# Products of a recurrent step on four 32-column tiles of the array instead of two 64-column tiles

## The chip, the cores and the metric

One core of one Trainium2 chip runs the whole program. The metric is the device time of one execution in microseconds (us); the time before is the median of three runs. The profile is of one execution, taken by the hardware profiler.

## What is computed

The reference is a small vision tower: patches are embedded to 576 tokens of 256 features (16 images of 36 tokens), and four blocks follow, each an attention-like part and a feed-forward part, with a layer norm ahead of each part. All of it is in 32-bit floats. The change is in the first block's attention-like part, a recurrent network over the 36 tokens of each image:

```
xb = jnp.einsum('bsd,ed->sbe', x, B)

def step(h, xb_t):
    h = jnp.tanh(h @ A.T + xb_t)
    y = h @ C.T
    return (h, y)
h0 = jnp.zeros((batch, d), dtype=x.dtype)
_, ys = jax.lax.scan(step, h0, xb)
out = jnp.transpose(ys, (1, 0, 2)) + x
```

After it come a layer norm, the residual and the other parts (a switch feed-forward of 8 experts, a state-space scan, more experts, and so on), which the change does not touch.

## The kernel before

Every engine has its own program, written out by hand, and they meet at semaphores. The state h is kept transposed: 256 features are two halves of 128 partitions, and the 16 images are columns. `h_z[:, k, t % 2, :]` holds half k of the state after step t: 16 columns of data, and beyond them zeros. `wrnn_s[:, 0, k, :]` holds the weights A, half k of the input.

Ahead of the loop, TensorE computes the contribution of the input for all 36 tokens into four banks of PSUM (banks 4 and 5 for even tokens, 6 and 7 for odd ones; one bank for each half of the output). Token t has its 16 columns at 16 * (t // 2) of its bank. The recurrent step t then adds its products onto those columns, with the accumulate flag, so that PSUM holds h @ A.T + xb_t. The products stream more than the 16 columns; the others are zeros and add nothing.

One step t, from 1 to 35, on TensorE (`rnn_step`, lines 763 to 781):
- wait for `rnn_h0` (half 0 of the state of step t-1 is written), then `product(0, 0)` and `product(1, 0)`: half 0 of the input into output halves 0 and 1
- wait for `rnn_h1`, then `product(0, 1)`, which raises `rnn_z0`, and `product(1, 1)`, which raises `rnn_z1`
- products of zeros (the tile `warm`, bfloat16) into bank 0, whose result nobody reads

`product(m, k)` makes output half m from input half k as two matmuls, one for each 64 columns of the weights: each goes to its own column tile of the array (PSUM partitions 0 to 63 and 64 to 127). A matmul of 32-bit floats is compiled to two loads of weights and two products, and the trace shows each: 8 matmuls of a step are 16 records of loads and 16 of products. All matmuls are issued at line 489, the helper `mm`.

ScalarE (lines 1174 to 1181) waits for `rnn_z0`, takes tanh of 16 columns of bank 4 or 6 into half 0 of `h_z` and raises `rnn_h0`; then the same for half 1. Ahead of both it waits for `rnn_kept` to be t-1. VectorE (lines 1784 to 1787) waits for both halves of a step, copies them into `HN`, the transposed state of all tokens, and raises `rnn_kept`. After the loop TensorE waits for the last `rnn_kept` and makes y = h @ C.T for all tokens (`token_products`).

SyncE issues all transfers of weights in an order of its own; those of the first experts' weights are issued at 41 to 43 us, while the loop runs. The program of each engine is itself fetched by transfers of an instruction queue.

Of the kernel before, what the change touches and what calls it, by code (L numbers as in the profile page):

```python
# [28 lines left out]
TT = 128  # L29
# [72 lines left out]
def tower(nc, patches, w_tok, w_rnn, w_moe0, b2_moe0, w_in, w_x, w_dt, w_out, w_l1, be2_l1, w_up, w_gates, w_down,  # L102
# [3 lines left out]
    with ctx:  # L106
        def sb(name, shape, dt=F32):
            return ctx.enter_context(nc.sbuf_tensor(name, shape, dt))
# [3 lines left out]
        def sem(name):  # L112
            if name not in sems:
                sems[name] = ctx.enter_context(nc.semaphore(name))
            return sems[name]


        PS = ctx.enter_context(nc.psum_tensor("PS", [128, 8, 512], F32))
# [4 lines left out]
        def TM(j, n=1):  # L123
            return PS[0:TILE_N[j], 4 + j // 2, (j % 2) * D:(j % 2 + n) * D]
# [29 lines left out]
        warm = sb("warm", [128, 512], BF16)  # L154
# [8 lines left out]
        wrnn_s = sb("wrnn_s", [128, 3, KD, D])  # L163
# [323 lines left out]
        def _(pe):  # L487
            def mm(out_, l, r, start=True, stop=True):
                return nc.tensor.matmul(out_, l, r, start=start, stop=stop, skip_group_check=True)  # L489
# [243 lines left out]
            def tsl(j):  # L733
                return slice(TT * j, TT * j + TILE_N[j])

            def hsl(h):
                return slice(TH * h, TH * (h + 1))
# [4 lines left out]
            for k in range(PATCH_K):  # L742
                pe.wait_ge(sem(f"ld_patch{k}"), 32)
                for j in range(NT - 1):
                    last = mm(TM(j), patch_s[:, k, tsl(j)], wtok_s[:, k, :], k == 0 and j % 2 == 0, k == PATCH_K - 1)
# [11 lines left out]
            for m in range(KD):  # L757
                for lh in range(2):
                    for k in range(KD):
                        xv = XT[:, k, 0:T].rearrange("p (b l) -> p l b", l=L)[:, lh:L:2, :]  # L760
                        last = mm(PS[:, 4 + 2 * lh + m, 0:TH], wrnn_s[:, 1, k, 128 * m:128 * (m + 1)], xv, k == 0, False)
            last.then_inc(sem("rnn_x"), 1)
            def rnn_step(t):

                def product(m, k, width=TT // 2):

                    at = NB * (t // 2)
                    for c in range(2):
                        last = mm(PS[64 * c:64 * (c + 1), 4 + 2 * (t % 2) + m, at:at + width],
                                  wrnn_s[:, 0, k, 128 * m + 64 * c:128 * m + 64 * (c + 1)],  # L770
                                  h_z[:, k, (t - 1) % 2, 0:width], False, False)
                    return last

                pe.wait_ge(sem("rnn_h0"), t)
                product(0, 0)
                product(1, 0)
                pe.wait_ge(sem("rnn_h1"), t)
                product(0, 1).then_inc(sem("rnn_z0"), 1)
                product(1, 1).then_inc(sem("rnn_z1"), 1)
                for c in range(2):  # L780
                    mm(PS[64 * c:64 * (c + 1), 0, 0:256], warm[:, 0:64], warm[:, 0:256])

            idle_products(2, 0)
            pe.wait_ge(sem("h_zero"), 1)
            for t in range(1, L):
                rnn_step(t)
# [68 lines left out]
            with pe.Fori(0, NS // 2) as i:  # L855
                for n in range(2):
                    pe.wait_ge(sem("hc_done"), 2 * i + (n + 3))
                    for d, ts, acc in Y_PARTS:
                        last = mm(acc, ident[:, :], hC[:, n, d, ts], False, False)
# [134 lines left out]
            for k in range(KI):  # L994
                pe.wait_ge(sem("h2_ready"), k + 1)
                for j in range(NT):
                    last = mm(TM(j), df[:, k, tsl(j)], wdn_s[:, k, :], False, k == KI - 1)
# [19 lines left out]
            for h in range(2):  # L1017
                for v in range(2):
                    for k in range(KD):
                        last = mm(PS[:, 2 * h + v, 0:TH], wlru_s[:, v, 128 * k:128 * (k + 1)], XT[:, k, hsl(h)],  # L1020
                                  k == 0, k == KD - 1)
# [1194 lines left out]
```

## Time and profile before

| | |
|---|---|
| median of 3 runs | 823.95 us (820.52 to 826.12) |
| the profiled execution | 827.89 us |
| its span, first to last instruction | 826.0 us |
| mean granted clock of TensorE, as a share of 2.4 GHz | 0.989 |
| TensorE products, busy | 742.0 us (90%) |
| TensorE weight loads, busy | 577.5 us (70%) |
| VectorE, ScalarE, GpSimd, busy | 350.0, 254.0, 133.3 us |

Busy shares are means over stages with different limits, so what a change in one stage is worth is read from that stage. The ends of products are modelled: a product's duration holds the time that it takes to pass through the array, and successive products overlap.

### The profile page before, as it was taken

Reading aid. Unit: us, or ns where it says so; the run is one execution under the profiler, and the core shown is the slowest. Engines: PE = TensorE matmul, PEld = TensorE weight load, DVE = VectorE, ACT = ScalarE, POOL = GpSimd, SP = SyncE. Lnnn points to the kernel's source line nnn. Section 1 sums busy time; section 2 is a strip of 40 time slices with the busy share of each in tenths; the row PEclk is TensorE's granted clock in tenths of the full one; section 3 lists DMA queues with packets and bytes.
Section 4 is the critical chain, followed back from the end, with each engine's and each line's share of the span. In section 5 each row is a group of like instructions: output and inputs, shape, how many; then the busy total and the mean of one; then the engine's idle time right before and its main releaser. Section 6 shows DMA issues by size and latency. Waiting matters only on the chain.

```text
span 826.0 us, 13258 instructions
## 1 busy us (share of the span) xinstructions
PE 742.0 (90%) x4752; PEld 577.5 (70%) x4752; DVE 350.0 (42%) x992; ACT 254.0 (31%) x596; POOL 133.3 (16%) x100
## 2 busy tenths in 40 slices
PE   8988899999865798989989799999989999999995
PEld 6565688996533356765655589889965558989984
DVE  3227530004899775667586411111137622111113
ACT  1223344442633413643772122212210212122210
POOL 2000200002099700131130400000040040000004
PEclk9999999999999999999999989999999999999997
DMA  8950018985456130000006329889930525889842
GB/s 315 365 218 1 20 36 293 325 299 194 139 133 152 43 115 1 0 1 0 1 1 274 120 77 321 284 302 314 337 114 1 216 71 191 298 304 319 315 156 87
DMA packets 39414, 139.46 MB, mean 169 GB/s; under 512 B 5712, under 2 KB 20368, under 8 KB 27984
## 3 DMA queue, kind: packets, MB, share of 16 engines
q1 hardware_dynamic: 37136, 133.06, 46.2%
q0 software_dynamic: 2240, 5.90, 2.3%
q8 instruction: 23, 0.38, 0.2%
q14 instruction: 15, 0.12, 0.0%
HBM read 127.58 MB, written 11.35 MB: 168 GB/s over the span
## 4 chain that ended last, share of the span: by engine, by line
PE 57%; DVE 15%; issue 10%; DMA 7%; ACT 4%; another core or an unknown queue 3%; POOL 2%; SPq 0%; DVEq 0%; ACTq 0%; POOLq 0%
PE PS L489 54%; DVE arena L1901 5%; DMA arena<-x_slots 3%; DMA arena<-w_moe 2%; PE PS L547 1%; PE PS L512 1%; DVE stats L1493 1%; ACT arena L1181 1%; DVE stats L1486 1%; POOL arena L1438 1%; DVE arena L2026 1%; DMA arena<-w_tok 1%; POOL arena L1425 1%; DMA arena<-bc_scratch 1%
## 5 line engine op out<-in xcount | busy, mean ns | idle before, releaser
L489 PE MATMUL PS<-arena 128*128 128x128 f32 (+2 forms) x2454 | 369.3, 310 | 14.1 <-DVE arena L2029 3.1
L489 PEld LDWEIGHTS PS<-arena 128*128 128x128 f32 x2454 | 325.6, 191 | 45.3 <-issue 10.9
L1694 DVE TENSOR_TENSOR arena<-arena,PS 128x384 f32<-128x384 f32 (+1 forms) x62 | 30.2, 487 | 209.7 <-ACT arena L1106 203.6
L489 PE MATMUL PS<-warm 128*128 128x512 bf16 (+2 forms) x441 | 98.3, 356 | 4.6 <-DVE rs L1477 3.3
L1106 ACT ACTIVATE arena<-PS 128x384 f32<-128x384 f32 x62 | 30.4, 490 | 168.1 <-PE PS L489 159.7
L1412 POOL DMA_INDIRECT arena<-y_slots,posu x25 | 23.8, 952 | 350.7 <-DMA y_slots<-arena 344.0
L489 PEld LDWEIGHTS PS<-warm 128*128 128x128 bf16 (+1 forms) x441 | 39.4, 101 | 46.5 <-DVE rs L1477 6.5
L1425 POOL TENSOR_TENSOR arena<-arena 128x1152 f32<-128x1152 f32 x16 | 56.3, 3520 | 34.0 <-DVE arena L1901 34.0
L489 PE MATMUL PS<-arena,ident 128*128 128x512 f32 (+1 forms) x128 | 38.0, 440 | 22.0 <-POOL arena L1425 22.0
L1399 POOL DMA_INDIRECT x_slots<-XH,posu x25 | 24.2, 967 | 173.4 <-DVE posu L1646 166.6
L1706 DVE SCALAR_TENSOR_TENSOR H<-arena,wgt,H 128x256 f32<-128x256 f32 (+1 forms) x25 | 12.0, 480 | 87.1 <-DMA arena<-y_slots,posu 86.6
L489 PEld LDWEIGHTS PS<-arena,ident 128*128 128x128 f32 x128 | 20.5, 190 | 39.8 <-POOL arena L1425 24.5
L1901 DVE TENSOR_TENSOR_SCAN arena<-PS,arena 128x576 f32<-128x576 f32 x32 | 41.5, 1339 | 0.1
L1241 ACT ACTIVATE PS<-arena 128x560 f32<-128x560 f32 x32 | 23.3, 731 | 36.0 <-DVE arena L1901 36.0
L1054 ACT ACTIVATE dev<-rs 128x5 f32<-128x5 f32 x19 | 4.1, 216 | 94.2 <-DVE rs L1477 94.2
L1111 ACT ACTIVATE arena<-PS,arena 128x128 f32<-128x128 f32 x80 | 22.8, 368 | 32.8 <-PE PS L489 32.8
L1119 ACT ACTIVATE arena<-PS 128x256 f32<-128x256 f32 x43 | 16.5, 383 | 39.9 <-PE PS L489 36.0
L489 PE MATMUL PS<-arena,wrnn_s 128*64 128x64 f32 x560 | 24.0, 228 | 3.9
L489 PEld LDWEIGHTS PS<-arena,wrnn_s 128*64 128x64 f32 x560 | 19.2, 137 | 11.7 <-ACT arena L1181 11.2
L1433 POOL TENSOR_TENSOR arena<-arena,rowv 128x512 f32<-128x512 f32 (+1 forms) x12 | 13.6, 1159 | 76.6 <-ACT arena L1288 76.6
L489 PE MATMUL PS<-XT,wx 128*128 128x384 f32 (+1 forms) x96 | 25.3, 408 | 0.5 <-ACT arena L1119 0.5
L489 PE MATMUL PS<-arena,wx 128*128 128x128 f32 (+2 forms) x80 | 18.7, 371 | 5.0 <-DVE arena L1675 4.4
(286 smaller groups left out, 847.9 us busy)
## 6 DMA issues: line engine op xcount, KB each, us to landing
arena<-w_moe SPq DMA_DIRECT2D x31, 1152.0 KB, 5.7
arena<-w_moe SPq DMA_DIRECT2D x31, 1024.0 KB, 6.2
arena<-w_moe SPq DMA_DIRECT2D x20, 1026.0 KB, 5.4
arena<-bc_scratch SPq DMA_DIRECT2D x32, 288.0 KB, 3.8
arena<-x_slots SPq DMA_DIRECT2D x41, 128.0 KB, 2.8
y_slots<-arena SPq DMA_DIRECT2D x40, 128.0 KB, 2.2
wx<-w_sh SPq DMA_DIRECT2D x1, 2176.0 KB, 16.2
wsh<-w_moe SPq DMA_DIRECT2D x1, 2052.0 KB, 16.1
```

The lines of the kernel that those rows point to most:

```text
L489: return nc.tensor.matmul(out_, l, r, start=start, stop=stop, skip_group_check=True)
L1106: nc.scalar.activation(sg_s[x][:, 0:3 * SB], PS[:, 2 * x, 0:3 * SB], ACT.Silu)\
L1111: last = nc.scalar.activation(hid_b[x][:, SB * c:SB * (c + 1)], PS[:, 2 * x, SB * c:SB * (c + 1)], ACT.Silu, bias=weights_of(name, b, p)[: ...
L1119: nc.scalar.activation(y_s[p], PS[:, 4 + p, 0:D], ACT.Copy).then_inc(sem("y_sb"), 1)
L1241: nc.scalar.activation(inner(dA[d]), inner(dl[:, d, :]), ACT.Exp, scale=A_s[:, d, bass.ds(n, 1)])\
L1399: pool.indirect_dma_start(x_slots, bass.IndirectOffsetOnAxis(ap=posu[0:TILE_N[j], k, j:j + 1], axis=0), tile(XH, j), None).then_inc(sem("s ...
L1412: pool.indirect_dma_start(Yg[0:TILE_N[j], k, j * D:(j + 1) * D], None, y_slots[0:SB * NBLK[name], :], bass.IndirectOffsetOnAxis(ap=posu[0: ...
L1425: nc.gpsimd.tensor_tensor(hC[:, n % 2, :, :], hs_[:, n % 2, :, :], bcC[:, n:n + 1, :].to_broadcast([128, KD, T]), ALU.mult)\
L1433: nc.gpsimd.tensor_tensor(u, u, row("g2", D, e)[0:TILE_N[j], None, :].to_broadcast([TILE_N[j], n, D]), ALU.mult)\
L1694: ins = v.tensor_tensor(hid_b[x][:, 0:full], sg_s[x][:, 0:full], PS[:, 2 * x + 1, 0:full], ALU.mult)
L1706: link(v.scalar_tensor_tensor(tile(H, j), Yg[0:TILE_N[j], k, j * D:(j + 1) * D], wgt[0:TILE_N[j], k, j:j + 1], tile(H, j), ALU.mult, ALU.add))
L1901: v.tensor_tensor_scan(hs_[:, n % 2, d], dA[d], dBx[:, n % 2, d], 0.0, ALU.mult, ALU.add)\
```

## The change

`product` makes four matmuls on column tiles of 32 (PSUM partitions 0 to 31, 32 to 63, 64 to 95 and 96 to 127), each with 32 columns of the weights, and streams 32 columns of `h_z` where it streamed 64. The products of zeros at the end of a step go to four tiles of 32 columns as well, with 256 columns streamed, as before; there are four of them instead of two. Waits and signals are the same, and so is the order of the calls.

```
-                def product(m, k, width=TT // 2):
+                def product(m, k, width=TT // 4):
 
                     at = NB * (t // 2)
-                    for c in range(2):
-                        last = mm(PS[64 * c:64 * (c + 1), 4 + 2 * (t % 2) + m, at:at + width],
-                                  wrnn_s[:, 0, k, 128 * m + 64 * c:128 * m + 64 * (c + 1)],
+                    for c in range(4):
+                        last = mm(PS[32 * c:32 * (c + 1), 4 + 2 * (t % 2) + m, at:at + width],
+                                  wrnn_s[:, 0, k, 128 * m + 32 * c:128 * m + 32 * (c + 1)],
                                   h_z[:, k, (t - 1) % 2, 0:width], False, False)
                     return last
...
-                for c in range(2):
-                    mm(PS[64 * c:64 * (c + 1), 0, 0:256], warm[:, 0:64], warm[:, 0:256])
+                for c in range(4):
+                    mm(PS[32 * c:32 * (c + 1), 0, 0:256], warm[:, 0:32], warm[:, 0:256])
```

## Rows read from the trace of the kernel before

**Rows 1.** Busy time by stretch: us, busy (instructions) by engine, TensorE clock, DMA share, GB/s.

```profile
core 0: us, PE busy (x) PEld busy (x) DVE busy (x) ACT busy (x) POOL busy (x), PEclk, DMA share, GB/s
33.30:64.90 31.60, 27.68 (x631) 20.32 (x630) 6.90 (x35) 8.83 (x69) 0.00 (x0) 1.00 0.60 214
57.00:62.00 5.00, 4.41 (x104) 3.33 (x106) 1.18 (x6) 1.32 (x11) 0.00 (x0) 1.00 0.01 3
62.00:67.00 5.00, 4.15 (x73) 3.14 (x68) 2.05 (x12) 2.52 (x11) 0.00 (x0) 1.00 0.02 3
67.00:72.00 5.00, 4.31 (x27) 3.29 (x26) 4.70 (x14) 1.55 (x3) 0.00 (x0) 1.00 0.00 0
72.00:82.00 10.00, 9.15 (x46) 5.52 (x44) 8.94 (x37) 2.15 (x6) 0.00 (x0) 1.00 0.00 0
82.00:92.00 10.00, 7.41 (x49) 4.91 (x49) 5.04 (x32) 3.71 (x9) 0.00 (x0) 1.00 0.00 1
```

**Rows 2.** Chain of waits through one step: start us, us, what.

```profile
45.16 0.59 PE PS L489 x12
45.75 0.02 issue
45.77 0.02 ACTq L1179
45.79 0.04 issue
45.83 0.19 ACT arena L1181
46.02 0.04 issue
```

**Rows 3.** Timeline of steps 1, 2, 14 and 35: start us, us, what [idle before].

```profile
33.34 0.19 PEld L489 LDWEIGHTS PS<-arena,wrnn_s 128*64 128x64 f32 x3 [0.46 <-issue]
...
34.22 0.55 PEld L489 LDWEIGHTS PS<-arena,wrnn_s 128*64 128x64 f32 x16 [0.26 <-ACT arena L1181]
...
44.92 0.26 ACT L1181 ACTIVATE arena<-PS 128x16 f32<-128x16 f32 x2 [0.65 <-PE PS L489]
45.16 0.55 PEld L489 LDWEIGHTS PS<-arena,wrnn_s 128*64 128x64 f32 x16 [0.33 <-ACT arena L1181]
45.16 0.69 PE L489 MATMUL PS<-arena,wrnn_s 128*64 128x64 f32 x16
45.28 0.20 DVE L1787 COPY arena<-arena 128x32 f32<-128x32 f32 x1 [0.71 <-ACT arena L1181]
...
45.67 0.28 PE L489 MATMUL PS<-warm 128*64 128x256 bf16 x2
...
64.14 0.18 ACT L1181 ACTIVATE arena<-PS 128x16 f32<-128x16 f32 x1
64.30 0.55 PEld L489 LDWEIGHTS PS<-arena,wrnn_s 128*64 128x64 f32 x16 [0.33 <-ACT arena L1181]
```

**Rows 4.** Groups by form, 33.3 to 65 us: xcount | busy us, mean ns | idle before.

```profile
L489 PE MATMUL PS<-arena,wrnn_s 128*64 128x64 f32 x560 | 24.0, 228 | 3.9
L489 PEld LDWEIGHTS PS<-arena,wrnn_s 128*64 128x64 f32 x560 | 19.2, 137 | 11.7 <-ACT arena L1181 11.2 <-issue 0.5
L489 PE MATMUL PS<-warm 128*64 128x256 bf16 x70 | 9.8, 273 | 0.0
```

**Rows 5.** Timeline, the first 0.03 us of step 14.

```profile
45.16 0.14 PEld L489 LDWEIGHTS PS<-arena,wrnn_s 128*64 128x64 f32 x2 [0.33 <-ACT arena L1181]
45.16 0.28 PE L489 MATMUL PS<-arena,wrnn_s 128*64 128x64 f32 x2
```

**Rows 6.** Timeline, loads of 128 columns with products of 32.

```profile
73.00 0.97 PE L489 MATMUL PS<-wx_s,YT 128*128 128x32 f32 x8
73.00 0.86 PEld L489 LDWEIGHTS PS<-wx_s,YT 128*128 128x128 f32 x7
```

**Rows 7.** Timeline, two 64-column tiles with products of 128.

```profile
16.86 1.02 PEld L489 LDWEIGHTS PS<-arena 128*64 128x64 f32 x18
```

**Rows 8.** Timeline, two products of 40 columns.

```profile
452.60 0.31 PE L489 MATMUL PS<-mks,tri 128*128 128x40 f32 x2
```

**Rows 9.** Groups by form, 485 to 600 us (full clock).

```profile
L489 PE MATMUL PS<-arena 128*128 128x128 f32 x641 | 76.5, 275 | 1.1 <-DMA arena<-w_moe 1.1
L489 PE MATMUL PS<-arena 128*128 128x256 f32 x170 | 41.5, 380 | 0.0
...
L489 PEld LDWEIGHTS PS<-arena 128*128 128x128 f32 x810 | 102.7, 192 | 5.1 <-issue 1.5
```

**Rows 10.** DMA queues, 33.3 to 65 us: packets, MB, share of 16 engines.

```profile
q8 instruction: 5, 0.08, 1.1%
```

**Rows 11.** Groups by form, 470 to 482 us (low clock).

```profile
L489 PEld LDWEIGHTS PS<-arena,wsh 128*128 128x128 f32 x4 | 1.1, 325 | 5.5 <-DVE arena L1675 5.5
```

**Rows 12.** Busy time by stretch, columns as in rows 1.

```profile
255.00:260.00 5.00, 2.43 (x9) 1.28 (x8) 4.97 (x5) 2.10 (x3) 4.71 (x2) 1.00 0.67 168
...
275.00:280.00 5.00, 2.38 (x8) 1.28 (x8) 4.89 (x4) 2.19 (x3) 4.74 (x2) 1.00 0.01 5
...
470.00:475.00 5.00, 1.20 (x4) 1.21 (x5) 0.35 (x1) 0.33 (x1) 0.91 (x1) 0.77 0.32 92
475.00:480.00 5.00, 5.00 (x23) 4.02 (x22) 1.99 (x6) 1.22 (x4) 0.00 (x0) 0.54 0.01 2
```

## The prediction

> **What bounds the kernel now.** I read the views from the whole to one step. The table by stage comes first: the loop of the recurrent network, which is all that the change touches, takes 31.6 of 826 us, at a granted clock of 1.00 [rows 1]. So a change of 1% of the kernel (8.2 us, about what a measurement here can tell from none) would need a quarter of this loop.
>
> The chain of waits inside the loop shows what one step is: TensorE for 0.59 us (12 product records), then ScalarE's tanh for 0.19, and hand-overs of 0.02 to 0.04 between them, and then TensorE again [rows 2]. The chain leaves TensorE after 12 of the step's 16 records, because tanh of half 0 needs only the first three of the four calls of `product`: (0,0), (1,0) and (0,1). The fourth, (1,1), and the warm products lie beside tanh. The steps are even: the loads of the second step begin at 34.22 and those of the 35th at 64.30 [rows 3], 33 steps of 0.911. Nothing else feeds the loop; the only wait of the load queue that isn't tanh is 0.5 us ahead of the first step [rows 3, 4].
>
> Inside a step the reader should see two things. The 16 weight loads take 0.55 us [rows 3] at 137 ns each [rows 4], and the first two stand inside 0.14 us together [rows 5]: the two column tiles run side by side, and 16 loads are 8 rounds. The second tile starts about 7 ns behind the first: the two warm products, 273 ns each [rows 4], take 0.28 together [rows 3]. The pitch of a round is (550 - 137 - 7) / 7 = 58 ns. The products keep the same pitch (0.69 us for 16, the last 222 to 228 long).
>
> **What the change does to a round.** What sets 58 ns? Loads of 128 columns with products of only 32 columns: 7 loads of 192 ns in 0.86 us, a pitch of 111 ns [rows 6]. Loads of 64 columns with products of 128: 18 loads of 137 ns, two tiles, in 1.02 us, a pitch of 110 ns [rows 7]. So a round takes the longer of load and stream, each about 0.83 ns a column beyond a few ns; with 64 and 64 both give 58. At 32 and 32, by the loads (111 to 58 over 64 columns) it is 58 - 26.5 = 31.5, by the streams (110 to 58) 32. I take 31.5, as all three rows lie on one line. The bounds are 28 (the few fixed ns gone as well) and 58 (no gain; a rival below).
>
> A 32-column product could have a floor of its own. The shortest products of the trace, 40 columns, start (310 - 276) = 34 ns apart, two of 276 ns in 0.31 us [rows 8], which is what 0.83 a column gives: no floor down to 40, and 32 is the next size down.
> The Trainium skill (TensorEngine Tiling (Array Packing), Instruction Overhead) says that each matmul carries some 60 cycles, that one of free size 1 takes as long as one of 60, and that a tiling factor should not be taken from a dimension that is already small. By that rule the round would be that of 60 columns, 3 ns less than now, and the kernel would gain 0.3 us where my sum gains 6. The two 40-column products speak against it.
>
> **The sum, step by step.** From the first load of a step to the end of the record that raises `rnn_z0`:
> - Six intervals (the first load, then five rounds) stand ahead of the last of the 12 records; each is 26.5 shorter: 6 x 26.5 = 159 ns gained. There are 24 records now, but on four tiles, so still six rounds.
> - The record that raises `rnn_z0` is on the fourth tile instead of the second: two more offsets of 7 ns: 13 lost. Four tiles at 7 ns are 27 ns, inside a round of 31.5: the offsets just fit.
> - That record itself is shorter by 32 columns. Products of 128 and 256 columns take 275 and 380 ns [rows 9], 0.82 a column: 26 gained (at least 0).
> Net 172 ns of 0.911 us, with tanh and the hand-overs as they are: a step of 0.739. 35 steps: 6.0 us.
>
> What keeps these edits from costing:
> - `rnn_h1`. Tanh of half 1 ends about 80 ns after half 0 (the pair takes 0.26, one 0.18 [rows 3]). Until TensorE needs it, product(0,0) and product(1,0) run: four rounds, about 228 ns now, about 120 after. 40 ns of cover stay; were they gone, each ns lacking would cost 35 ns, and behind the waiting load stand half of the step's products. Half 1's own end moves the same way: `rnn_z1` comes two rounds after `rnn_z0` (63 ns instead of 116), ahead of the time when ScalarE is free of half 0 (80 ns), so ScalarE sets it, as now.
> - Warm products. Four of 256 columns instead of two. The two now take 0.28 at 273 each [rows 3, 4], so they too run side by side; four add 14 ns. Even one after another they would take 4 x 105 ns (256 columns at half of 0.82, one pass instead of two). After the change the last round ends some 0.30 us into the step, and the next begins at 0.74: 0.44 is enough for either. If not, the excess would fall on every step.
> - More instructions: 16 records of loads and 16 of products a step more, and 4 of the warm ones. Fetching the program shows as 5 transfers of the instruction queue in the loop [rows 10]; there may be twice as many in less time. The steps of now run at 0.911 through all five, so I count nothing; at worst ten stalls of 0.5 us (the only such wait in the loop [rows 4]) would eat 5 of the 6 us.
> - What follows. The loop ends 6 us earlier. From 57 to 92 us the DMA engines are idle (share 0.00 to 0.02 [rows 1]), so no transfer of the next stages is late: the expert weights landed before 57. What starts after the loop (projection, statistics) depends on the loop alone, and moves with it. The whole gain reaches the end.
> - `rnn_kept`, for which tanh of step t waits, is given by VectorE's copy of step t-2: 0.20 us long, starting 0.10 after the second tanh ends [rows 3], well inside two steps of 0.74.
>
> **How it stands to the median.** The profiled execution took 827.89 us, 1.9 of them outside its span; less 6.0 it would take 821.9. The median shown is 823.95, and 823.95 - 6.0 = 817.9, which I give.
>
> **Rivals.**
> 1. Loads or streams of only two tiles run at once, or a short product has a floor: rounds of four tiles take 58 as before. Then only the last record is shorter, less its offset: 13 ns a step, 0.5 us: 823.5. For it: no row shows more than two column tiles at work. Against it: with two, loads and products of both tiles overlap with nothing lost (the pitch of two tiles is on the line of the single-tile rows). Chance 0.13.
> 2. Slower: starts have a common pace whatever the tile. The path to `rnn_z0` holds 24 product starts instead of 12. With a pace of p ns a start, it takes about 28 + 23 p + 196 (first load, starts, last record) against 571 ns now (0.59 less the release). It costs nothing up to 7.9 (four in 31.5), is even at 15, and at the mean pitch of today's records, 29 (two in 58), a step is 320 ns longer: 11.2 us, 835.1. For it: 29 ns a start is the densest that any stretch of the loop shows over several rounds. Against it: starts inside a pair are 7 ns apart [rows 5], and the pair's pitch doubles when the columns double [rows 7], so tiles and not starts set it. Chance 0.07.
> The Trainium skill (TensorE: Matmul & The Clock Gate, Wait — 56ns, not 53.3ns?) says that start-to-start of matmuls never drops below about 25 ns, however small they are. By an estimate from that page the step would be 28 + 575 + 196 = 799 instead of 571 to `rnn_z0`, and the kernel 832. The pair inside 0.14 us disagrees where the two products are on different tiles.
> 3. The clock falls to 1.2 GHz in the loop. Products and loads would occupy 8 x 31.5 + 107 = 359 of 739 ns (49%), where they now occupy 8 x 58 + 107 = 571 of 911 (63%). Where the clock was low, loads of 128 columns took 325 ns [rows 11] against 192 [rows 9], 1.7 times as much: the new path of 399 ns would take 678, 107 more than now: 3.7 us, 827.7. For it: the clock fell after a stretch in which TensorE was busy for 1.20 of 5 us [rows 12]. Against it: it held 1.00 where busy was 2.38 and 2.43 of 5 [rows 12], a share like the new one. Chance 0.06.
>
> **How the numbers follow.** Forecast 0.72; the rest (0.02) is for stalls of the program's fetch. The forecast's own spread: rounds of 28 to 34, offsets and last record give 5.0 to 7.0 us, and the three runs of before lie 820.5 to 826.1 apart, so the median itself is good to about 2 us: 815 to 820.5. That holds about 0.7; rival 1 brings the range up to 824.5. Below 815.7 (faster by over 1%) lies only the tail of the forecast with a favourable median: 0.18. Above 832.2 lies the worse half of rival 2: 0.04. The rest, 0.78, is within 1%.
>
> **What would show it.** Right: load and product records of 128x32 with 32 columns, 1120 each, the products about 196 ns; 32 loads of a step in about 0.38 us; the first four loads within 0.03 us of each other; steps of 0.74; the loop from 33.3 to about 59; ScalarE's wait per step 0.65 down to 0.48; the clock at 1.00. Rival 1: pairs of starts, 32 loads in 0.55. Rival 2: even starts, no rounds to be seen, and a step over 0.91. Rival 3: a clock under 1.00 in the stretch. The prediction is wrong if the offsets of four tiles don't fit a round, if `rnn_h1` becomes the wait in the middle of the step, or if the loop shortens and a later wait grows by as much.

## The result: 1.2% slower, and the profile after

| | before | after |
|---|---|---|
| median of 10 runs each | 824.34 us (820.52 to 830.24) | 834.28 us (829.13 to 838.43) |
| after / before | | 1.0123, interval 1.0089 to 1.0157 |
| the profiled execution, its span | 827.89 us, 826.0 | 841.54 us, 839.7 |
| from the first tanh of the recurrence to the last | 33.0 to 65.1: 32.1 us | 32.9 to 74.3: 41.4 us |
| mean granted clock | 0.989 | 0.977 |

The forecast was 817.9 us and its range ended at 824.5. The kernel became 9.9 us slower by the medians. The recurrence, which I expected to be 6.0 us shorter, is 9.3 us longer, and that is the loss: what follows the loop starts later by as much. (The two profiled executions lie 13.7 us apart. What follows the last tanh took 752 to 766 us in the eleven profiled executions of this document, though only one of the kernels changes anything there; so single executions differ by more than the effect.)

The page of the changed kernel, head and queue part:

```profile
span 839.7 us, 14518 instructions
...
PE 743.1 (88%) x5382; PEld 575.7 (69%) x5382; DVE 350.0 (42%) x992; ACT 254.6 (30%) x596; POOL 133.3 (16%) x100
...
q8 instruction: 28, 0.46, 0.2%
```

TensorE has 630 more products and 630 more loads, 1260 records in all, and the queue that fetches the program moved 28 packets, 0.46 MB, where it moved 23 and 0.38 before. 0.08 MB over 1260 records is about 64 bytes a record, and a packet of 16 KB is then 256 records.

The load queue's timeline after the weights have landed answers to [rows 3] (start us, us, what, idle before and what ended it):

```profile
57.84 0.35 PEld L489 LDWEIGHTS PS<-arena,wrnn_s 128*32 128x32 f32 x32 [0.38 <-ACT arena L1181]
...
63.10 0.30 PEld L489 LDWEIGHTS PS<-arena,wrnn_s 128*32 128x32 f32 x26 [0.44 <-issue]
63.29 0.12 PEld L489 LDWEIGHTS PS<-warm 128*32 128x32 bf16 x3
63.32 0.11 PEld L489 LDWEIGHTS PS<-arena,wrnn_s 128*32 128x32 f32 x1
63.35 0.10 PEld L489 LDWEIGHTS PS<-warm 128*32 128x32 bf16 x1
63.82 0.35 PEld L489 LDWEIGHTS PS<-arena,wrnn_s 128*32 128x32 f32 x32 [0.37 <-ACT arena L1181]
64.06 0.14 PEld L489 LDWEIGHTS PS<-warm 128*32 128x32 bf16 x4
64.58 0.35 PEld L489 LDWEIGHTS PS<-arena,wrnn_s 128*32 128x32 f32 x32 [0.38 <-ACT arena L1181]
64.83 0.14 PEld L489 LDWEIGHTS PS<-warm 128*32 128x32 bf16 x4
65.35 0.30 PEld L489 LDWEIGHTS PS<-arena,wrnn_s 128*32 128x32 f32 x25 [0.38 <-ACT arena L1181]
66.56 0.12 PEld L489 LDWEIGHTS PS<-arena,wrnn_s 128*32 128x32 f32 x4 [0.92 <-issue]
```

Read it twice. First, an undisturbed step: 32 loads in 0.35 us, and the next step begins 0.76 us later (63.82, 64.58, 65.35), where it was 0.911. The array does nearly what I said. Second, the two waits put down to "issue". They stand in the middle of a step, where no semaphore is waited for. Count the loads from 63.10 to the stall that ends at 66.56: 26+3+1+1, 36, 36, 25, which is 128; with as many products, 256 records. The other stalls of the loop, at 40.02, 46.23, 52.71, 59.64, 70.02 and 74.03, lie on the same grid of 256 records (between 52.71 and 59.64 there are 512, one boundary having passed unnoticed). TensorE runs out of program at the end of each packet, that is, of each transfer of the instruction queue.

The trace's records of the transfers bear it out. Each packet of the loop, and the end of the stall behind it, in us:

| packet starts | takes | stall ends |
|---|---|---|
| 37.62 | 0.88 | 40.02 |
| 43.89 | 0.94 | 46.23 |
| 50.35 | 0.93 | 52.71 |
| 53.83 | 0.92 | (no stall) |
| 57.31 | 1.14 | 59.64 |
| 60.77 | 1.00 | 63.10 |
| 64.25 | 0.95 | 66.56 |
| 67.59 | 0.93 | 70.02 |
| 71.06 | 1.39 | 74.03 |

Each stall ends 2.3 to 2.4 us after a packet's start (the last one 3.0); in the runs below, all 13 stalls inside the loop end 2.2 to 2.6 us after one. The packet without a stall started 2.3 us ahead of its boundary, just in time. A packet takes about as long beside the transfers of weights as without them. What differs is when it starts: 3.9 and 4.1 us after the end of the stall before it while the weights come in, 1.0 to 1.2 us with the DMA engines idle.

The chain of waits through a whole step and a stalled one, answering to [rows 2]:

```profile
57.84 0.45 PE PS L489 x24
58.29 0.02 issue
58.31 0.02 ACTq L1179
58.33 0.04 issue
58.37 0.19 ACT arena L1181
...
58.61 0.38 PE PS L489 x21
58.99 0.65 issue
59.64 0.27 PE PS L489 x6
```

0.45 us stands for the 0.59 of before; then the next step loses 0.65 with only three products missing until tanh could go.

Who waited for what from 33 to 75 us (us in total, times, longest):

```profile
PEld PS L489 <- issue: 13.2, 9, 3.5
PEld PS L489 <- ACT arena L1181: 12.1, 33, 0.4
```

Before, the wait on "issue" was 0.5 us, once [rows 4]. And the table by stretch, columns as in [rows 1]:

```profile
33.00:40.00 7.00, 4.00 (x231) 2.52 (x229) 1.39 (x7) 1.75 (x14) 0.00 (x0) 1.00 1.05 359
40.00:43.40 3.40, 3.28 (x128) 2.05 (x128) 0.59 (x3) 0.89 (x8) 0.00 (x0) 0.50 1.01 333
43.40:46.20 2.80, 0.06 (x1) 0.00 (x0) 0.20 (x1) 0.14 (x2) 0.00 (x0) 0.99 1.02 419
...
49.10:52.70 3.60, 0.28 (x17) 0.15 (x11) 0.13 (x1) 0.00 (x0) 0.00 (x0) 0.50 0.65 236
52.70:57.00 4.30, 4.13 (x163) 2.57 (x163) 0.79 (x4) 1.19 (x10) 0.00 (x0) 0.50 0.03 8
57.00:74.00 17.00, 10.53 (x608) 6.92 (x605) 3.37 (x17) 4.52 (x35) 0.00 (x0) 1.00 0.02 5
```

While the transfers of weights fill the DMA engines (share 1.05 to 0.65), the stalls are 2.05, 3.10 and 3.46 us long and 6.2 and 6.5 us apart: 256 records per 6.3 us, 40 a us. Later, with the DMA engines idle (0.02), they are 0.44 to 1.46, and 3.46 apart (the last two 4.01): 74 records a us. A step of 0.765 us holds 72 records, 94 a us. Before it held 36 in 0.911, 40 a us: no more than the slower of the two paces. The clock stood at 0.50 from 40.0 to 43.4 and from 46.9 to 57.0, each time behind a stall of 2 to 3 us, and steps there take 0.91.

The sum closes, though a stall delays its step by up to 0.2 us more or 0.4 less than it lasts: stalls 13.2 - 0.5 = 12.7 more; about eleven steps at the low clock, 0.15 each, 1.6 more; 35 steps shorter by 0.911 - 0.765 = 0.146, 5.1 less: +9.2, against +9.3 seen.

### The profile page after: what moved, and what is told of

Its sections match the earlier page's. It is cut to its first block, busy times and chain, and to the rows that moved or that the text cites. A ratio compares the mean times of both kernels' runs of the same rounds, so it can differ in the third digit from the quotient of the medians.

```text
span 839.7 us, 14518 instructions
## 1 busy us (share of the span) xinstructions
PE 743.1 (88%) x5382; PEld 575.7 (69%) x5382; DVE 350.0 (42%) x992; ACT 254.6 (30%) x596; POOL 133.3 (16%) x100
## 4 chain that ended last, share of the span: by engine, by line
PE 56%; DVE 14%; issue 11%; DMA 9%; ACT 4%; POOL 3%; another core or an unknown queue 2%; SPq 1%; DVEq 0%; POOLq 0%; ACTq 0%
PE PS L489 52%; DMA arena<-x_slots 4%; DVE arena L1901 3%; DMA arena<-w_moe 2%; DMA arena<-bc_scratch 2%; POOL arena L1425 1%; PE PS L547 1%; PE PS L512 1%; DVE stats L1493 1%; DVE stats L1486 1%; POOL arena L1438 1%; DVE arena L2026 1%; DMA arena<-w_tok 1%; ACT arena L1181 1%
## 5 line engine op out<-in xcount | busy, mean ns | idle before, releaser
L489 PE MATMUL PS<-warm 128*128 128x512 bf16 (+2 forms) x511 | 101.7, 358 | 8.6 <-DVE rs L1477 4.5
L1901 DVE TENSOR_TENSOR_SCAN arena<-PS,arena 128x576 f32<-128x576 f32 x32 | 41.6, 1340 | 0.0
L489 PE MATMUL PS<-arena,wrnn_s 128*32 128x32 f32 x1120 | 20.1, 213 | 13.4 <-issue 8.9
L489 PEld LDWEIGHTS PS<-arena,wrnn_s 128*32 128x32 f32 x1120 | 15.2, 124 | 22.2 <-ACT arena L1181 12.1
L1787 DVE COPY arena<-arena 128x32 f32<-128x32 f32 x36 | 7.1, 198 | 43.8 <-ACT arena L1181 43.8
```

The lines of the kernel that those rows point to most:

```text
L1901: v.tensor_tensor_scan(hs_[:, n % 2, d], dA[d], dBx[:, n % 2, d], 0.0, ALU.mult, ALU.add)\
```

## The experiments

The theory (F): TensorE's program arrives slower than four tiles consume it; the stalls and, after them, the clock are the whole loss, and the array's gain is real. Its rivals: the transfers of weights alone cause it (and the rest is the clock), the doubled warm products do (W), or four tiles are themselves slow (T). A loop written as a hardware loop on TensorE should need no new program after its first turn, and serves as the test of F. The expectations put the loop at 31.9 us before and 39.9 changed, counted between other ends than in the table, which has 32.1 and 41.4 from the first tanh to the last.

| kernel | median us | ratio to before, interval | first to last tanh, us |
|---|---|---|---|
| before (its profiled execution) | | 1 | 32.1 |
| after | 834.28 | 1.0123 (1.0089 to 1.0157) | 41.4 |
| tiles of before, ten more small products | 831.97 | 1.0043 (1.0011 to 1.0076) | 35.6 |
| after, weights sent after the loop | 831.79 | 1.0040 (1.0001 to 1.0079) | 34.0 |
| hardware loop, 32-column tiles | 824.74 | 0.9951 (0.9917 to 0.9985) | 29.3 |
| hardware loop, 64-column tiles | 827.18 | 0.9976 (0.9945 to 1.0006) | 34.1 |
| after, no warm products | 834.18 | 1.0098 (1.0064 to 1.0132) | 36.7 |
| before, warm products on four tiles | 825.32 | 0.9978 (0.9945 to 1.0011) | 32.2 |
| hardware loop, step 1 in place | 823.47 | 0.9963 (0.9928 to 0.9998) | 28.4 |
| the same, four steps to a turn | 824.46 | 0.9964 (0.9932 to 0.9996) | 30.6 |
| the best, all of it computed | 820.62 | 0.9922 (0.9893 to 0.9950) | 28.5 |

Each group of runs has its own runs of the kernel before beside it (medians 829.30, 827.13 and 826.99), so kernels are compared by ratio, or by the span of tanhs in the profile.

**More records, nothing else.** The kernel before, with 12 warm products of 64 columns in place of two of 256: 56 records a step instead of 36, while its products keep their tiles.

```
-                for c in range(2):
-                    mm(PS[64 * c:64 * (c + 1), 0, 0:256], warm[:, 0:64], warm[:, 0:256])
+                for c in range(12):
+                    mm(PS[64 * (c % 2):64 * (c % 2 + 1), 0, 0:64], warm[:, 0:64], warm[:, 0:64])
```

> The kernel before (two tiles of 64 columns, 64 columns streamed); only the two warm products of 256 columns at the end of a step are made twelve of 64 columns, six on each tile, so that a step has 56 load and product records instead of 36, in time in which TensorE waits anyway. Theory F (TensorE's program is fetched too slowly: the stalls come from the number of instructions per us): stalls of 1 us and more while the weight transfers run (33 to 57 us), none or short ones after, the loop 3 to 8 us longer than the 31.9 of before. Theory T (the four tiles or the denser starts are themselves slow): the loop stays within 0.3 us of 31.9, no wait over 0.5 us in it.

Its load queue, a stretch of the timeline and its waits in two stretches, 33 to 57 and 57 to 67 us:

```profile
50.23 0.25 PEld L489 LDWEIGHTS PS<-arena,wrnn_s 128*64 128x64 f32 x6 [1.56 <-issue]
...
PEld PS L489 <- issue: 3.6, 2, 2.1
...
PEld PS L489 <- ACT arena L1181: 0.6, 4, 0.2
```

The recurrence grew by 3.5 us, and two stalls of 3.6 us in all make it, both while the weights load; from 57 on there is none. The clock stayed at 1.00, so this is the fetch without the clock. 56 records in 0.91 us are 61 a us: more than the 40 beside the transfers, less than the 74 without. The first stall began only at 48.7, after more than 15 us at this pace beside the transfers, so a short stretch without stalls does not show that its pace can be kept up.

**The transfers moved away.** The changed kernel, with SyncE's clearing of slots and the expert weights behind the loop.

```
             sp.wait_ge(sem("pool_const"), 2)
+            sp.wait_ge(sem("rnn_kept"), L)
```

> The changed kernel; SyncE starts the zeroing of the slots and the first experts' weights only when the recurrent loop is over. Theory F: the stalls of 2.2 to 3.6 us vanish, since no transfer stands in the way of the program's; those of 0.5 to 0.9 us every three to four steps stay, as the program is still consumed faster than one fetch after another brings it; the clock stays at 1.00; the loop takes about 34 us instead of 39.9. Theory T: the loop stays at 39 to 40 us with the same waits.

Waits of the load queue from 32.9 to 75 us (the added line moves line numbers by one), and two stretches:

```profile
PEld PS L490 <- issue: 5.3, 9, 1.2
...
33.00:44.10 11.10, 7.89 (x477) 5.26 (x480) 2.59 (x13) 3.38 (x26) 0.00 (x0) 0.99 0.03 8
44.10:57.50 13.40, 12.06 (x468) 7.47 (x468) 2.56 (x13) 3.33 (x26) 0.00 (x0) 0.50 0.02 6
```

With the DMA engines idle (0.03, 0.02) the stalls of 2 to 3.5 us are gone, and nine waits of up to 1.2 remain, seven of them inside the loop. So transfers lengthen a stall but don't cause it. One expectation missed: the clock still fell to 0.50 for 13.4 us. One stall, of 1.21 us until 41.6, preceded that here, and stalls of 0.86 and 0.57 us a second fall at 64.4, while in the changed kernel five stalls of 0.44 to 1.46 us from 57 to 74 us left it at 1.00. The recurrence stays 1.9 us longer than before, at 34.0: 4.5 more of stalls inside the loop, about 2.2 for fifteen steps at the low clock and 5.1 gained make 1.6 of it.

**The loop as a hardware loop.** TensorE's steps 2 to 35 become 17 turns of two steps. Every turn runs the same code, here with fixed columns, so every step adds onto column 320 of its bank, into which VectorE copies the input's part two steps ahead; products of zeros clear these columns first. The same loop with the tiles of before is the control.

```
-            for t in range(1, L):
-                rnn_step(t)
+            rnn_step(1, 1)
+            with pe.Fori(1, L // 2) as i:
+                rnn_step(2 * i, 0)
+                rnn_step(2 * i + 1, 1)
...
+                pe.wait_ge(sem("rnn_kept"), 1 if isinstance(t, int) else t - 1)
...
+            def x_in(t):
+                return v.tensor_copy(PS[:, 4 + 2 * (t % 2):6 + 2 * (t % 2), 320:320 + NB],
+                                     PS[:, 4 + 2 * (t % 2):6 + 2 * (t % 2), NB * (t // 2):NB * (t // 2 + 1)])
```

> The changed kernel (four tiles of 32 columns), but the steps 2 to 35 are a hardware loop on TensorE of two steps, so that their instructions are fetched once. For fixed addresses VectorE copies the input's part of step t+2 to fixed columns of the bank after step t, and TensorE waits for a register's value. Theory F: no stall in the loop; steps of 0.77 us, up to 0.1 more for the branch and the waits on registers; the loop 27 to 30 us, the kernel 819 to 823. Theory T: stalls of 0.5 to 3.6 us as in the changed kernel, the loop at 38 us or more.

> The same hardware loop with the tiles of before (two of 64 columns). Theory F: steps of 0.91 to 1.0 us, the loop 32 to 35 us, 5 us (35 times 0.147) longer than with four tiles in the same hardware loop, the kernel 824 to 828. Theory T: this one is shorter than the loop with four tiles.

Load queue with 32-column tiles, two steps; then with 64-column tiles:

```profile
46.59 0.35 PEld L489 LDWEIGHTS PS<-arena,wrnn_s 128*32 128x32 f32 x32 [0.39 <-ACT arena L1186]
...
47.41 0.34 PEld L489 LDWEIGHTS PS<-arena,wrnn_s 128*32 128x32 f32 x29 [0.44 <-DVE PS L1790]
```

```profile
45.88 0.55 PEld L489 LDWEIGHTS PS<-arena,wrnn_s 128*64 128x64 f32 x16 [0.32 <-ACT arena L1186]
...
46.85 0.58 PEld L489 LDWEIGHTS PS<-arena,wrnn_s 128*64 128x64 f32 x16 [0.40 <-issue]
```

No stall is left with either, though the weights still load in the same time. (The 0.40 put down to "issue" stands between two steps, where the other step waits 0.32 for tanh: it holds the wait for tanh and the loop's own cost.) The instruction queue moved one packet from 33 to 62 us with 32-column tiles, and none from 33 to 74 us with 64. The 32-column loop is 4.8 us shorter than its control, and a step 0.15: that is the change's own worth (35 x 0.146 = 5.1). The control is 2.0 us longer than the unrolled loop of before: each turn of two steps takes 0.08 us more, at the loop's branch or for VectorE's copy, 1.4 us in 17 turns, and the rest is the first step, which waits for VectorE's copies. So what made four tiles lose is the supply of instructions and not the array.

**Fewer records.** The changed kernel without its warm products: 64 records a step. And the other half of the change alone: the warm products on four tiles, the rest as before (40 records).

```
-                for c in range(4):
-                    mm(PS[32 * c:32 * (c + 1), 0, 0:256], warm[:, 0:32], warm[:, 0:256])
```

> The changed kernel without the warm products of the loop: 64 load and product records a step, written out as before. Theory F (fetch of the program): with fetches 3.45 us apart at best, as in the run with later transfers, 256 records of 64 B each serve 4 steps, so 0.86 us a step is the best pace where 0.765 is possible: stalls of 0.2 to 0.5 us every four steps after 57 us, of 2 us and more before it; the loop 35 to 39 us. Theory W (the four warm products are what costs): no stalls, steps of 0.74 to 0.77, the loop 27 us.

> The other part alone: the kernel before, its products on two tiles of 64 columns, with only the warm products on four tiles of 32; 40 records a step. Theory F: 44 records per us, at the edge of what the fetches bring while the weights are loaded: the loop 31.9 to 34 us, at most two stalls, none after 57 us. Theory W: stalls or steps as in the changed kernel, the loop 36 us or more.

Without warm products, two stretches (PEclk is the column ahead of the DMA share) and one step; then the waits of the load queue with only the warm products changed, 33 to 65 us:

```profile
33.00:37.00 4.00, 2.54 (x192) 1.98 (x192) 1.15 (x6) 1.31 (x10) 0.00 (x0) 1.00 1.09 375
38.00:74.00 36.00, 23.67 (x914) 18.61 (x907) 8.81 (x42) 9.08 (x61) 0.00 (x0) 0.50 0.39 142
...
58.49 0.52 PEld L489 LDWEIGHTS PS<-arena,wrnn_s 128*32 128x32 f32 x32 [0.39 <-ACT arena L1179]
```

```profile
PEld PS L489 <- ACT arena L1181: 6.4, 33, 0.2
PEld PS L489 <- issue: 0.5, 1, 0.5
```

W falls from both sides. Four warm products instead of two cost nothing measurable; without any, the loss stays, in part by another way: the clock is at 0.50 from 37.3 us on, ahead of the first stall (which ends at 39.0), and a step is 0.91 although its loads are still on four tiles. At that pace 64 records are 70 a us, and no stall remains after 57 us; two of 2.1 and 2.4 us stand before it, beside the transfers. So the loop of 36.7 us lies where F expected it, but the short stalls that F expected after 57 us did not come, and the low clock stands in their place. Clock and fetch can't be had separately by thinning the program here.

**A better hardware loop, and how much program stays.** Step 1 on its own column, so that it need not wait for VectorE; and the same with four steps to a turn, some 290 records, 18 KB. In these two kernels the clearing products lose the input's part of step 1; nothing else differs, and the instructions are the same.

```
-                    at = 320
+                    at = 0 if isinstance(t, int) and t == 1 else 320
...
-            with pe.Fori(1, L // 2) as i:
-                rnn_step(2 * i, 0)
-                rnn_step(2 * i + 1, 1)
+            rnn_step(2, 0)
+            rnn_step(3, 1)
+            with pe.Fori(1, L // 4) as i:
+                for u in range(4):
+                    rnn_step(4 * i + u, u % 2)
```

> The hardware loop with four tiles of 32 columns, and step 1 adds onto the input's part in its place, so that TensorE needn't wait for VectorE's copies ahead of it. Theory F: as the hardware loop before, its first step 0.85 to 0.95 us instead of 1.43: the loop 28.6 us instead of 29.1, the kernel 0.5 to 0.7% faster than the kernel before. Theory T (the tiles are slow): slower than the kernel before.

> The same with four steps in the body of the hardware loop (some 290 instructions, 18 KB, more than one fetch of 16 KB), steps 2 and 3 ahead of it. If a body of that size stays where it was fetched to: no stalls, the 0.08 us of the branch only every fourth step, the loop 27.9 us. If the body is fetched again in every turn: a stall of 0.5 us or more in each of the eight turns, the loop 33 us or more.

The load queue with four steps to a turn, its only long stall, and two stretches:

```profile
40.52 0.30 PEld L489 LDWEIGHTS PS<-arena,wrnn_s 128*32 128x32 f32 x26 [2.41 <-issue]
...
41.60:45.00 3.40, 3.14 (x142) 1.89 (x131) 1.08 (x8) 1.03 (x8) 0.00 (x0) 0.50 1.00 401
45.00:63.00 18.00, 13.14 (x833) 8.86 (x837) 6.64 (x46) 5.94 (x46) 0.00 (x0) 1.00 0.37 148
```

Step 1 in place took 0.9 us off the first loop; the kernel gained 0.4% (0.0 to 0.7), where 0.5 to 0.7 were expected. With four steps a turn the loop of 30.6 us lies between the two expectations, 27.9 and 33: the first turn stalled once, for 2.41 us, and the clock fell behind it; later turns have neither, so a body of more than one packet is kept as well. The branch comes half as often, but the longer first turn costs more than that.

**The best.** The two-step loop with the clearing products adding their zeros, so that all is computed.

```
-                last = mm(PS[:, 4 + b, 320:320 + TT // 2], warm[:, 0:128], warm[:, 0:TT // 2])
+                last = mm(PS[:, 4 + b, 320:320 + TT // 2], warm[:, 0:128], warm[:, 0:TT // 2], False)
```

> The hardware loop of two steps with four tiles of 32 columns, step 1 in its place, and the four products of zeros that prepare the fixed columns add to their bank instead of starting it anew, so that all of the computation is done. Theory F: no stall, steps of 0.765 and 0.847 in turn, the loop 28.3 us (31.9 before, 39.9 changed), the kernel 0.3 to 0.7% faster than the kernel before. Theory T: slower than the kernel before.

One step of its load queue, its tanhs (ns min/median/max, first and last start), its instruction queue and the clock:

```profile
46.45 0.35 PEld L489 LDWEIGHTS PS<-arena,wrnn_s 128*32 128x32 f32 x32 [0.39 <-ACT arena L1187]
...
L1187 ACT ACTIVATE arena<-PS x72: 177/184/185, 33.1 to 61.6; 128x16 f32<-128x16 f32 x72
...
q8 instruction: 1, 0.02, 0.3%
...
33.00:57.00 24.00, 16.99 (x1051) 11.33 (x1049) 8.69 (x58) 7.83 (x60) 0.00 (x0) 1.00 0.79 286
```

One packet of program in the whole loop instead of nine, a clock of 1.00, a recurrence of 28.5 us instead of 32.1, and a kernel 0.8% faster than before (0.5 to 1.1%). The loop accounts for 3.6 us, 0.44%; the interval lies above that, and where the rest comes from I have not found. The loop with step 1 in place, with the same instructions, came to 0.4%, and the 64-column control was no slower than before although its recurrence is 2.0 us longer; so what a kernel as a whole gains is known here only to some tenths of a per cent, and the comparison of recurrences is the firmer one.

## Why the prediction was wrong

**The step that failed** is "More instructions". It saw the queue, five transfers in the loop, and concluded from steps that run evenly through all five that twice as many would cost nothing. That they pass unnoticed at 40 records a us says nothing of 94. The step asked whether a fetch hurts and never what the fetch can deliver. Its worst case, ten stalls of 0.5 us, took the size of a stall from the one wait in sight; there were eight of 0.44 to 3.46, 12.7 us. From rows of before alone the need could have been had: 1261 records [rows 1] and five packets [rows 10] in the loop are some 250 records a packet, so 72 records in 0.74 us want one every 2.6 us, where one came every 6.3, and beside transfers. What the fetch yields no row showed, and for that an unknown with both ends belonged in the range.

The Trainium skill (Runtime: NRT & Kernel Launch, Instruction fetch mechanics) has each engine's program refilled in blocks of 16 KiB, 256 instructions, by a queue of its own: the stalls every 256 records agree. It goes on that fetch is hidden, because the sequencer dispatches slower than the refill, and that kernels do well to be unrolled. The measurement disagrees here: the unrolled loop waited 13.2 us on it, and a hardware loop took that away.

**The terms of the sum.** The round held: 32 loads in 0.35 us with a load of about 111 ns and the fourth tile 20 ns behind the first give (350 - 111 - 20) / 7 = 31.3 ns, where 31.5 was said. The offsets fit the round. The last record's 26 ns were not gained: the path is 0.446 for 0.593, 0.147 shorter and not 0.172, and the step 0.765 and not 0.739. The signal of the record that raises `rnn_z0` comes 0.25 us after its start in both kernels (at full clock), although its modelled end comes earlier, so here a shorter stream did not release sooner. That mis-sized term is worth 35 x 0.026 = 0.9 us.

**The covers.** `rnn_h1` did not become a wait within the step, but for 0.17 us in one step behind a stall, and the warm products cost nothing, as the kernel with them alone shows. What follows the loop moved with it, but later and not earlier.

**The rivals.** Rival 1, no gain from four tiles, falls: the hardware loops differ by 4.8 us through the tiles alone. The prediction also set against its sum a round of 60 columns, 3 ns shorter than before, from the rule of 60 cycles in the Trainium skill (TensorEngine Tiling (Array Packing), Instruction Overhead). The round of 31.3 ns rules that out; but the prediction had taken cycles for columns of 32-bit floats. By an estimate from the rule itself, 60 cycles at 2.4 GHz are 25 ns, and neither this round nor the 34 ns of the 40-column products is short enough to test it. Rival 2 had the right sign, and its price for 29 ns a start was near what came (835.1), but by luck and for a wrong reason: of the 0.45 us of an undisturbed path the last record takes 0.25 from its start to its signal, so 24 products start within 0.20 us, about 9 ns apart, and no pace of starts shows. What binds comes per 256 records. The Trainium skill (TensorE: Matmul & The Clock Gate, Wait — 56ns, not 53.3ns?) has starts no closer than about 25 ns; on four tiles the trace disagrees. Rival 3, the clock, came true behind the stalls, and a step at 1.2 GHz takes 0.91, not the 1.02 that I worked out: 0.15 more on eleven steps, 1.6 us. The kernel without warm products adds a second way to it: there the clock fell before any stall, and in the hardware loops, with warm products and without stalls, it held 1.00.

## What to carry to other kernels

Splitting a product into smaller tiles multiplies its instructions, so beside the array's time work out the records per us that the engine would consume, and compare that with the densest stretch in the trace that runs without waits on "issue": here 40 to 44 a us beside heavy transfers and up to 70 without were sustained; 61 beside them and 94 in either case were not. The stretch must be long, too: at 61 beside transfers 15 us passed before the first stall. When stalls of an engine recur after a fixed count of its records, nothing is waited for, and a packet of the instruction queue starts ahead of each stall's end, it is the program that is missing, as here. Then a short hardware loop can make a change pay that loses when unrolled: 0.992 against 1.012 of the time before.

## What the runs showed of the hardware

- The instruction queue brought TensorE 256 records per 3.46 us (once 4.01) with the DMA engines otherwise idle, and 256 per 6.2 to 6.5 us beside transfers at a share of about 1 to 0.65. A packet itself took 0.9 to 1.4 us; the pace came from when it started, 1.0 to 1.2 us after TensorE had gone on with the packet before, or 3.9 to 4.1 us beside the transfers. TensorE went on 2.2 to 3.0 us after a packet's start. Why a packet starts no sooner was not tried.
- Four column tiles of 32 run side by side at full rate: 32 loads of 128x32 in 0.35 us.
- At full clock a product's signal came 0.25 us after its start whether it streamed 64 columns or 32.
- The clock went to 1.2 GHz behind stalls of 0.6 to 3.1 us, but not by their length alone: stalls of 1.56 and 2.1 us with 12 warm products a step left it at 2.4 GHz, one of 2.41 us with four did not, and with no warm products it fell before any stall.
